# The token stage laid out with tokens on the partitions, and run block by block over all images

**Profile.** One profiled execution on the slowest core, in us unless ns is written; L12 is line 12 of the kernel. 1 busy time (PEld: TensorE's weight loads), 2 busy tenths in 40 slices (PEclk: granted clock), 3 DMA queues, 4 the chain that ended last, 5 costly groups with the idle time before them and its releaser, 6 DMA issues. The chain is left out here.

```text
span 4221.8 us, 44966 instructions
## 1 busy us (share of the span) xinstructions
PE 3660.4 (87%) x10357; PEld 1494.2 (35%) x10357; DVE 3135.2 (74%) x3626; ACT 2374.8 (56%) x3630; POOL 2755.7 (65%) x1286
## 2 busy tenths in 40 slices
PE   6998999989999889999899998985598978888787
PEld 2333333333333333333333333332263433333333
DVE  4999999999989999999999899996402224445454
ACT  4665555665556656556655566551306855555555
POOL 3999999999999989999999999995000000011010
PEclk8999999999999999999999999998798988888887
DMA  4677666776667766667766677665772310101000
GB/s 146 206 218 219 226 211 207 217 229 212 215 207 216 228 202 227 211 208 217 229 212 216 206 218 224 213 221 139 187 163 75 90 47 1 30 0 30 7 23 16
DMA packets 245362, 693.11 MB, mean 164 GB/s; under 512 B 119766, under 2 KB 120856, under 8 KB 193592
## 3 DMA queue, kind: packets, MB, share of 16 engines
q1 hardware_dynamic: 242320, 690.02, 54.4%
q10 hardware_dynamic: 2824, 1.00, 0.1%
HBM read 648.63 MB, written 42.29 MB: 164 GB/s over the span
## 5 line engine op out<-in xcount | busy, mean ns | idle before, releaser
L905 POOL TENSOR_TENSOR m_c_sb<-m_hs,m_c_sb 128x1024 f32<-128x1024 f32 x768 | 1794.7, 2354 | 115.6 <-DVE m_hs L808 73.6
L492 PE MATMUL m_y_ps<-m_c_sb,m_ident 128*128 128x512 f32 x3072 | 1565.7, 617 | 0.0
L808 DVE TENSOR_TENSOR_SCAN m_hs<-m_da,m_carry,m_b_ps 128x512 f32<-128x512 f32 x896 | 1112.4, 1265 | 0.0
L1809 POOL CAST t_h<-t_a 128x1024 fp8e5<-128x1024 f16 x64 | 73.2, 1144 | 1231.1 <-DVE t_a L1774 1231.1
L492 PEld LDWEIGHTS m_y_ps<-m_c_sb,m_ident 128*128 128x128 f32 x3072 | 588.0, 197 | 701.3 <-issue 625.2
L808 DVE TENSOR_TENSOR_SCAN m_hs<-m_b_ps,m_carry,m_inflow 128x512 f32<-128x512 f32 x640 | 808.6, 1264 | 0.0
L874 POOL TENSOR_TENSOR m_inflow<-m_du,m_inflow 128x1024 f32<-128x1024 f32 x320 | 754.3, 2357 | 21.0 <-DMA m_inflow<-bc_rows 20.4
L677 ACT ACTIVATE m_b_ps<-m_delta,m_scan_w 128x512 f32<-128x512 f32 x640 | 437.1, 686 | 565.4 <-DVE m_hs L808 565.4
L793 DVE TENSOR_TENSOR m_b_ps<-m_du,m_b_ps 128x512 f32<-128x512 f32 x896 | 608.8, 680 | 144.9 <-PE m_b_ps L506 140.2
L677 ACT ACTIVATE m_da<-m_delta,m_scan_w 128x512 f32<-128x512 f32 x896 | 619.2, 708 | 1.4 <-DVE m_delta L740 0.2
L506 PE MATMUL m_b_ps<-m_b_parts,m_sel 96*128 96x512 bf16 x896 | 351.7, 394 | 189.7 <-DVE m_hs L808 182.4
(11 more groups left out here) (173 smaller groups left out, 4451.0 us busy)
## 6 DMA issues: line engine op xcount, KB each, us to landing
m_c_sb<-bc_rows SPq DMA_DIRECT2D x256, 1024.0 KB, 4.6
m_c_sb<-bc_rows SPq DMA_DIRECT2D x256, 512.0 KB, 6.3
m_inflow<-bc_rows SPq DMA_DIRECT2D x192, 512.0 KB, 5.7
m_inflow<-bc_rows SPq DMA_DIRECT2D x256, 256.0 KB, 7.2
seq<-m_xr SPq DMA_DIRECT2D x32, 384.0 KB, 8.4
c_band<-band_dram SPq DMA_DIRECT2D x96, 112.0 KB, 3.3
m_xa<-in_x SPq DMA_DIRECT2D x16, 384.0 KB, 6.2
m_xr<-in_x SPq DMA_DIRECT2D x16, 384.0 KB, 5.5
```

The costliest lines, as they stand in the source:

```text
L492: last = mm(y_ps[:], ident[:], c_sb[:, QUAD * (q % C_RING) + slot, :], start=False, stop=(s == QUADS_T - 1 and slot == QUAD - 1))
L808: nc.vector.tensor_tensor_scan(hs[:, u % RING, :], factor, inflow_of, carry[:, u:u + 1], ALU.mult, ALU.add).then_inc(h_ready, 1)
L905: nc.gpsimd.tensor_tensor(c_sb[:, slot + i:slot + i + 2, :], hs[:, u % RING:u % RING + 2, :], c_sb[:, slot + i:slot + i + 2, :], ALU.mult) ...
```

**Old kernel.**

| what | value |
|---|---|
| time, median of 3 runs | 4227.35 us (4218.16 to 4232.89) |
| the profiled execution | 4223.6 us, span 4221.8 us, mean granted TensorE clock 0.924 |
| PE, PEld (weight load) | 3660.4 us (87%), 1494.2 us (35%) |
| DVE | 3135.2 us (74%) |
| ACT | 2374.8 us (56%) |
| POOL | 2755.7 us (65%) |

**Computes.**

```python
x = _L0_conv_ref(x, ...)
x = _L1_conv_ref(x, ...)
t = _to_tokens(x)
t = t + _L2_attn_ref(_ln_t(t), ...)      # softmax-free: (q k^T / 4) v per head, 6 heads of 16
t = t + _L2_ffn_ref(_ln_t(t), ...)       # fp8e5 products: relu(q(W1) q(x) + b1), then W2, 96 -> 384 -> 96
t = t + _L3_attn_ref(_ln_t(t), ...)
t = t + _L3_ffn_ref(_ln_t(t), ...)
x = _from_tokens(t, x)
```

**Modification.** Tokens lie on the partitions now (128 tokens x 96 channels, four such tiles a chunk), and all four images stay in SBUF. The first block is run for all images, then the second; there are no loops over images, but one unrolled list of 85 steps in which each engine does one part of the work of several chunks, the MLP 12 steps and more behind the attention's start. The LayerNorm's sums come from bn_stats and bn_aggr on VectorE. The key-value product is taken from the 97x97 product of the normalised tokens with themselves, summed over an image, and the key and value weights. Chunks are transposed by TensorE at the entry, before the projection, before the MLP's first product, and at the exit.

```diff
-FEED_STEPS = CHUNKS + 5
-HEAD = 3
+PHASES = BLOCKS * BATCH
+ALL_CHUNKS = PHASES * CHUNKS
+IN_CHUNKS = BATCH * CHUNKS
+LEAD = 12
+OUT_AT = 8
+LAST_STEP = ALL_CHUNKS + LEAD + OUT_AT + 1
+TURN = CHUNKS + 3
+IO_RING = 4
+HN_RING = 6
+HT_RING = 16
...
-        tok = sb("tok", [CH, CHUNKS, N])
-        hn = sb("hn", [CH + 1, CHUNKS, N])
+        tok = sb("tok", [P, BATCH, TOK // P, CH])
+        xin = sb("xin", [CH, IO_RING, N])
+        xout = sb("xout", [CH, IO_RING, N])
+        st = sb("st", [P, 2, 2 * TT, 6])
+        mv = sb("mv", [P, 4, 2 * TT, 2])
+        hn = sb("hn", [P, HN_RING, TT, CH + 1])
+        hn_t = sb("hn_t", [CH + 1, HT_RING, N])
+        gram_sb = sb("gram", [CH + 1, CH + 1])
...
+        def place(k):
+            n, c = divmod(k, CHUNKS)
+            blk, b = divmod(n, BATCH)
+            return blk, b, slice(TT * c, TT * (c + 1))
+
+        def turn(s):
+            n, step = divmod(s - TURN, CHUNKS)
+            return n if step == 0 and 0 <= n < PHASES else None
...
-            attend(0, 0, 0, range(HEAD))
-            with eng.Fori(0, BATCH - 1) as b:
-                for blk in range(BLOCKS):
-                    block_phases(b, blk, False)
...
         @block.tensor
         def _(pe):
...
+            def project(k):
+                n = k // CHUNKS
+                pe.wait_ge(S["att_w_ready"], BEGUN + n + 1)
+                pe.wait_ge(S["ht_copied"], BEGUN + k + 1)
+                pe.wait_ge(S["att_added"], BEGUN + k)
+                for i in range(TT):
+                    last = mm(att_ps[:, i * CH:(i + 1) * CH], hn_t[:, k % HT_RING, i * P:(i + 1) * P], att[:, n % 2, :],
+                              start=True, stop=True)
+                last.then_inc(S["att_ready"], 1)
+
+            def output_chunk(s, k):
+                pe.wait_ge(S["tok_done"], BEGUN + k + 1)
+                pe.wait_ge(S["ht_copied"], BEGUN + min(s - 2, ALL_CHUNKS))
+                pe.wait_ge(S["out_copied"], BEGUN + k - IN_CHUNKS)
+                tiles = at(k)
+                for i in range(TT):
+                    last = transpose(at_ps[0:CH, i * P:(i + 1) * P], tiles[:, i, :], ident[:])
+                last.then_inc(S["out_ready"], 1)
+
+            def fc2(k):
+                blk = place(k)[0]
+                pe.wait_ge(S["h8_act"], BEGUN + k + 1)
+                pe.wait_ge(S["h8_pool"], BEGUN + k + 1)
+                pe.wait_ge(S["y2_ready"], BEGUN + k)
+                hold(pe, "fc2_go")
+                for i in range(TT):
+                    for m in range(MT):
+                        last = mm(fc2_ps[:, i * CH:(i + 1) * CH], h8[:, k % 2, m, i * P:(i + 1) * P], w2[:, blk, m, :],
+                                  start=(m == 0), stop=(m == MT - 1))
+                last.then_inc(S["fc2_ready"], 1)
+
+            def ffn_transposed(k):
+                pe.wait_ge(S["f_normed"], BEGUN + k + 1)
+                pe.wait_ge(S["x8_ready"], BEGUN + k)
+                for i in range(TT):
+                    last = transpose(ft_ps[0:CH, i * P:(i + 1) * P], xn[:, k % 2, i, :], ident[:])
+                last.then_inc(S["ft_ready"], 1)
+
+            def att_transposed(s, k):
+                pe.wait_ge(S["a_normed"], BEGUN + k + 1)
+                pe.wait_ge(S["ht_copied"], BEGUN + k)
+                pe.wait_ge(S["out_copied"], BEGUN + outputs_by(s))
+                for i in range(TT):
+                    last = transpose(at_ps[0:CH + 1, i * P:(i + 1) * P], hn[:, k % HN_RING, i, :], ident[:])
+                last.then_inc(S["at_ready"], 1)
+
+            def gram(k):
+                n, c = divmod(k, CHUNKS)
+                if c == 0:
+                    pe.wait_ge(S["m_copied"], BEGUN + n)
+                for i in range(TT):
+                    tile = hn[:, k % HN_RING, i, :]
+                    last = mm(gram_ps[0:CH + 1, 0:CH + 1], tile, tile, start=(c == 0 and i == 0),
+                              stop=(c == CHUNKS - 1 and i == TT - 1))
+                last.then_inc(S["gram_ready"], 1)
+
+            def keys(n):
+                pe.wait_ge(S["gram_copied"], BEGUN + n + 1)
+                mm(gram_ps[0:CH + 1, P:P + CH], gram_sb[:], qkv[:, n // BATCH, CH:2 * CH], start=True, stop=True).then_inc(S["yk_ready"], 1)
+
+            def values(n):
+                pe.wait_ge(S["yk_copied"], BEGUN + n + 1)
+                mm(gram_ps[0:CH, 2 * P:2 * P + CH], qkv[:, n // BATCH, 2 * CH:3 * CH], yk[:], start=True, stop=True).then_inc(S["vk_ready"], 1)
...
+            for s in range(LAST_STEP):
+                n, f = turn(s), s - LEAD
+                if n is not None: keys(n)
+                for i in (2 * s + 2, 2 * s + 3):
+                    if i < IN_CHUNKS: input_chunk(i)
+                if s in (TURN - 2, TURN - 1): prepare(s - TURN + 2)
+                if s == LEAD: pe.wait_ge(S["w_done"], BEGUN + 3 * BLOCKS)
+                if s == LEAD: pe.wait_ge(S["bias_done"], BEGUN + 1)
+                if live(f): project(f)
+                if written(f - OUT_AT): output_chunk(s, f - OUT_AT)
+                if live(f - 6): fc2(f - 6)
+                if n is not None: values(n)
+                if live(f - 2): ffn_transposed(f - 2)
+                if live(f - 3): fc1(f - 3)
+                if n is not None: weighted(n)
+                if live(s - 2): att_transposed(s, s - 2)
+                if n is not None: queries(n)
+                if live(s - 3): gram(s - 3)
...
         @block.scalar
         def _(act):
...
+            def rstd(s):
+                part = slice(0 if live(s - 1) else TT, 2 * TT if live(s - 1 - LEAD) else TT)
+                act.wait_ge(S["a_stats"], BEGUN + min(s, ALL_CHUNKS))
+                act.wait_ge(S["f_stats"], BEGUN + max(s - LEAD, 0))
+                act.wait_ge(S["exp_done"], BEGUN + max(s - 2, 0))
+                fn(lg[:, s % 2, part], mv[:, (s - 1) % 4, part, 1], ACT.Ln, bias=eps_c[:]).then_inc(S["log_ready"], 1)
+                act.wait_ge(S["log_ready"], BEGUN + s)
+                act.wait_ge(S["a_normed"], BEGUN + min(max(s - 4, 0), ALL_CHUNKS))
+                act.wait_ge(S["f_normed"], BEGUN + max(s - 4 - LEAD, 0))
+                fn(r[:, (s - 1) % 4, part], lg[:, s % 2, part], ACT.Exp, scale=-0.5).then_inc(S["exp_done"], 1)
+
+            def copy_ht(k):
+                act.wait_ge(S["at_ready"], BEGUN + k + 1)
+                act.wait_ge(S["att_ready"], BEGUN + max(k - HT_RING + 1, 0))
+                fn(hn_t[:, k % HT_RING, :], at_ps[0:CH + 1, :], ACT.Copy).then_inc(S["ht_copied"], 1)
...
+            for s in range(LAST_STEP):
+                n, f = turn(s), s - LEAD
+                if n is not None: copy_gram(n)
+                if live(s - 1) or live(f - 1): rstd(s)
+                if live(s - 3): copy_ht(s - 3)
+                if n is not None: copy_keys(n)
+                for i in (2 * s + 2, 2 * s + 3):
+                    if i < IN_CHUNKS: input_chunk(i)
+                if s in (TURN - 2, TURN - 1): prepare(s - TURN + 2)
+                if live(f - 7): second(f - 7)
+                if written(f - OUT_AT): output_chunk(f - OUT_AT)
+                if live(f - 3): quantise(f - 3)
+                if live(f - 4): hidden(f - 4)
+                if n is not None: copy_p1(n)
+                if live(f - 5): quantise_hidden(f - 5)
+                if n is not None: copy_m(n)
...
         @block.vector
         def _(dve):
...
+            def normalise(k):
+                slot = (k + LEAD) % 4
+                dve.wait_ge(S["exp_done"], BEGUN + k + LEAD + 1)
+                dve.wait_ge(S["ft_ready"], BEGUN + max(k - 1, 0))
+                tiles = at(k)
+                for i in range(TT):
+                    last = ts(xn[:, k % 2, i, :], tiles[:, i, :], mv[:, slot, TT + i, 0:1], r[:, slot, TT + i:TT + i + 1],
+                              ALU.subtract, ALU.mult)
+                last.then_inc(S["f_normed"], 1)
+
+            def partial(s, half, k, done):
+                tiles = at(k)
+                for i in range(TT):
+                    last = nc.vector.bn_stats(st[:, s % 2, half * TT + i, :], tiles[:, i, :])
+                last.then_inc(S[done], 1)
+
+            def whole(s, half, done):
+                for i in range(half * TT, (half + 1) * TT):
+                    last = nc.vector.bn_aggr(mv[:, s % 4, i, :], st[:, s % 2, i, :])
+                last.then_inc(S[done], 1)
...
+            for s in range(LAST_STEP):
+                n, f = turn(s), s - LEAD
+                if s == TURN - 1: prepare()
+                if live(f - 5): bias_relu(f - 5)
+                if live(f - 1): normalise(f - 1)
+                if live(f):
+                    add_attention(f)
+                    dve.wait_ge(S["att_added"], BEGUN + f + 1)
+                    dve.wait_ge(S["f_stats"], BEGUN + max(f - 1, 0))
+                    partial(s, 1, f, "f_pre")
+                if n is not None: mask(n)
+                if live(s):
+                    if s < IN_CHUNKS:
```

(242 more changed lines are left out.)

245 lines of the change are left out of this document (47 added, 198 removed).

**Predicted.** TensorE was taken to bound the token stage: steps of 502 us, eight joins at 2 and a setup of 5 make 523 instead of 789, saving 266. That gave 3,960 us, between 3,890 and 4,050.

**Effect.** Run time went down by 8.4%.

The changed kernel takes 3867.46 us (median of 4 runs, 3857.49 to 3896.93), the kernel before 4230.12 us on the same chip (4 runs): a ratio of 0.9157 with a 95% interval of 0.9127 to 0.9187, or 363 us less. It is faster, by more than the 267 us forecast, and outside the stated range on its low side.

The account below looks back on a forecast made before the run.

Parts of the forecast that it names:

- that TensorE still bounds: Token stage: TensorE sets each step, 6.5 us in the first block and 7.3 in the second, waits included.
- the 52 steps between filling and draining: Middle of the token stage's unrolled list: 32 steps at 6.5 us and 20 at 7.3.
- the joins: Token stage: eight joins at 2 us each, added to the 502 us of steps.
- Four transposes: TensorE, per chunk: transposes at 0.29 us each, eight in the first block (2.3 us), four more in the second.
- The 12 narrow fc2 matmuls: TensorE, per chunk: the MLP's second product as 12 narrow matmuls bounded by their weight loads, 1.7 us.
- The projection: TensorE, per chunk: the projection priced like the old product, 0.85 us.
- The filling: Start of the token stage's unrolled list: 12 steps at 4.5 us, with a separate setup of 5 us.
- the draining: End of the token stage's unrolled list: 12 steps at 6 us, then 9 at 2.5.
- The fear that the step's chain would run across the engines one after another: Token stage: sums, rstd, normalisation, transpose in series, 72 steps at 11 us, kernel 4,260 us; chance of slower 0.04.
- the forecast's own 5 to 6 us for VectorE: VectorE, per chunk: 20 small operations at 0.2 us plus two large ones, 5 or 6 us, under TensorE.

**Why the prediction was wrong, though it had the direction.**

**The main cause.** The time fell because the change took about half of TensorE's busy time (630 us of the token stage before, 320 after) out of a stage that TensorE bounded. Before, TensorE was busy for 10.0 us of a chunk's 12.1; after, for 4.5 us of 5.8. With four fp32 matmuls of 96x512 a chunk put back, the size of the old LayerNorm sums, the kernel took 4048.39 us instead of 3867.46, and the token stage 605 us instead of 427. With the old key and value projection put back as well it took 4138.61 us and the stage 691, against 789 before. So 264 of the 362 us saved in the stage come back with work of TensorE (178 with the sums, 86 with keys and values).

**The other 98 us.** With both put back, TensorE is busy for 605 of the stage's 691 us; before, it was for 630 of 789. So about 73 of the 98 us are time in which TensorE stood idle before, and 25 are busy time. These 25 mix several things. The change's transposes stay in that run (117.6 us), while the projection and the MLP's two products have 60.6 us less than before. And the granted clock differs, 1.00 of 2.4 GHz in a steady stretch against 0.84 on average before, between its two levels: the same 256 matmuls of the sums take 237.6 us in the one and 310.9 in the other (76.4 + 69.6 + 84.5 + 80.4). First the stage before (length, then busy us and instructions of PE, PEld, DVE, ACT and POOL, clock, DMA share, GB/s) and its four groups of sums (busy us, mean ns | idle before):

```profile
3432.60:4221.80 789.20, 630.50 (x2094) 296.33 (x2094) 373.70 (x663) 440.15 (x663) 73.20 (x64) 0.84 0.06 18
...
L1592 PE MATMUL t_stat_ps<-t_tok,t_mean_w 96*96 96x512 f32 x128 | 84.5, 748 | 31.1 <-ACT t_sq L1666 31.0
L1597 PE MATMUL t_stat_ps<-t_sq,t_mean_w 96*96 96x512 f32 x128 | 80.4, 715 | 17.7 <-ACT t_sq L1661 17.7
L1542 PE MATMUL t_stat_ps<-t_tok,t_mean_w 96*96 96x512 f32 x128 | 76.4, 683 | 20.3 <-ACT t_sq L1666 19.8 <-ACT t_w L1651 0.5
L1547 PE MATMUL t_stat_ps<-t_sq,t_mean_w 96*96 96x512 f32 x128 | 69.6, 627 | 7.2 <-ACT t_sq L1661 7.2
```

With both put back the stage reads:

```profile
3444.20:4135.30 691.10, 605.25 (x3854) 417.57 (x3854) 299.89 (x1558) 286.20 (x575) 359.44 (x448) 0.97 0.07 21
```

No run undid the order alone, so how much of the 98 belongs to the missing waits and how much to the clock stays open.

**The step that failed: that TensorE still bounds, at 6.5 us a step in the first block and 7.3 in the second.** The forecast had 354 us for the 52 steps between filling and draining, and 16 more for the joins; they took 293 together (3472 to 3765 us). Two things went wrong in it:

- TensorE's terms were sized from the wrong rows. Four transposes were taken at 1.15 us, from three run at the very start of the stage; in the stream they take 0.60 us at a granted clock of 1.00 and 0.67 on average. The 12 narrow fc2 matmuls were taken at 1.7 us, 0.14 for each weight load, from the old product, which had three loads a chunk, each ahead of 512 columns. In the run of twelve the loads are busy for 40.7/768 = 0.05 us each, beside the matmuls, and the 12 cost 0.73 us. The projection was too low instead, 0.85 for 1.09. The sum is 5.0 us a chunk in the first block, not 6.5 to 6.8. TensorE even had room in the step: with one of the four matmuls of the sums put back, 1.1 us a chunk, GpSimd kept its 122 operations in 100 us.
- GpSimd wasn't priced at all. The change moves the normalisation, the second bias and the addition of the MLP's result to it, beside the cast that it had. It is busy for 249 of 255 us in the steady stretch, and up to the exit's transposes it sets the step of 5.8 us: with half of its normalisation left out (1.44 us a step) the step fell to between 4.4 and 5.4 us and the stage by 34 us, while 1.5 us less of VectorE's statistics left GpSimd at the same 122 operations in 100 us. VectorE was busy for 97%, but in part because its operations wait beside GpSimd's: three bias operations took 2.47 us there and 0.88 between two of GpSimd's operations. In the last 12 of the 52 steps, with the exit's transposes, the step stayed at 5.8 us even with GpSimd's work cut. Another path is as long there; six lines of TensorE make up 57% of its chain, and no run varied it alone.

**Smaller terms.** The filling was forecast at 59 us with its setup and took 40; the draining at 94 and took 95. The eight joins were forecast at 2 us each: GpSimd is at 98% through the stretch that holds most of them, so by its share they cost next to nothing there. The fear that the step's chain would run across the engines one after another, with 11 us a step, didn't come true: four engines were 68 to 98% busy in the same 5.8 us.

The two errors had opposite signs: TensorE was put too high, and the engine that is at 5.8 us was left out. Had TensorE alone been sized rightly, at 5.0 us, the largest term would have been the forecast's own 5 to 6 us for VectorE, and the time near the measured one by luck. VectorE did measure 5.6 us a chunk, but with its waits beside GpSimd in it.

**What to carry to other kernels.**

When a change takes work off the bounding engine, price every engine that receives work, small operations included, and let the largest sum be the new step; here it was GpSimd, with four operations of 128x96 that cost half of it. Take an operation's price from a stream of it at the clock that the new stage will have, not from a stage's first microseconds. A weight load's price, too, hangs on what runs around it: 0.14 us where each went ahead of 512 columns, 0.05 in a run of twelve narrow matmuls. Two engines that are both 97% busy can be told apart by taking the same amount off each, and the whole stretch has to be looked at: in its last part, halving the normalisation bought nothing.

**What the runs showed of the hardware.**

- **GpSimd takes over twice as long as VectorE for the same small operation.** A 128x96 fp32 subtract-and-multiply with both scalars per partition takes GpSimd 0.68 us at best (median 0.69, mean 0.72), its cast of 128x1024 from fp16 to fp8 1.04 to 1.10. VectorE does the same subtract-and-multiply in 76.9/256 = 0.30 us of busy time, GpSimd in 181.8/256 = 0.71. One shape can't tell a fixed cost from a cost per column.
- **VectorE's fp16 tensor_scalar waits for some of GpSimd's operations, whole ones.** In the kernel before, all 192 of the 128x512 bias operations took 344 to 355 ns; in the changed kernel they take 318 to 1123. In the steady step three of them take 2.47 us beside GpSimd's two additions and its cast, and end at 3619.61 us, 0.15 us after the cast. The Trainium skill, on the page "SBUF — State Buffer", section "Who interferes with whom", says that a VectorE instruction in a two-port mode, which tensor_scalar can enter, contends with GpSimd, and that the one that comes second is blocked for the other's whole instruction. The trace agrees for the additions and the cast; the mode itself isn't in it. Beside GpSimd's own tensor_scalar, which the page doesn't except, no such wait is seen: with three quarters of VectorE's statistics left out, the three bias operations took 0.95 us inside it:

```profile
3604.27 2.96 POOL L1878 TENSOR_SCALAR t_hn<-t_tok,t_mv,t_r 128x96 f32<-128x96 f32 x4
...
3604.41 0.95 DVE L1800 TENSOR_SCALAR t_a<-t_y,t_b 128x512 f16<-128x512 f16 x3 [0.76 <-POOL t_h L1886]
```

- **A transpose costs TensorE less than an fp32 matmul of about its width.** It stands as one record where such a matmul stands as two (256 against 512 for 64 chunks of four). At a granted clock of 1.00, with the four matmuls of the sums put back, four of 128 columns took 0.60 us, and four fp32 matmuls of 97 columns 0.85:

```profile
3645.07 0.60 PE L1629 MATMUL t_at_ps<-t_ident,t_hn 128*97 128x128 f32 x4
3645.51 0.85 PE L1639 MATMUL t_gram_ps<-t_hn 128*97 128x97 f32 x8
```
